# A decoder layer on one core: the recurrent part takes other slots within a step

## The chip, the cores and the metric

The kernel runs on one core of a Trainium2 chip. The core has five engines with a queue of instructions each: TensorE (PE, its weight loads PEld), VectorE (DVE), ScalarE (ACT), GpSimd (POOL) and SyncE (SP, which here only starts DMAs). The metric is the device time of one launch in microseconds (us). Every engine works through its own list strictly in order; semaphores are the only tie between the lists.

## The reference

For 16 sequences of 256 tokens by 256 channels the layer computes three sublayers, each added to its input and followed by a layer norm over the channels (float32 throughout):

- **The recurrent part.** The first axis of x is the time of this sublayer, so sequence l mixes with sequence l-1: k, v and r are projections of `mu*x + (1-mu)*x_prev`. With ek = exp(k), two decayed sums run over l: of ek (state Sd) and of ek·v (state Sn). The output is sigmoid(r)·num/den, with den = Sd + exp(u)·ek and num likewise, and then a projection W_out.
- **Cross attention** with 16 heads of 16 channels, 256 queries by 256 keys in each sequence. Keys and values come from a context of 192 channels.
- **A mixture of experts**: a router picks 4 of 16 experts for each token (2 of 4 groups first), and one shared expert works on all tokens.

## The kernel before

The kernel is software-pipelined by hand over *steps* s = -2 to 15 (one sequence enters per step), and each step has eight *slots* g = 0 to 7. In step s, sequence b = s+2 is in the recurrent part, a = s+1 is finished there and gets its norm, its queries and its keys, sequence s is in attention (two heads in each slot), and t = s-1 goes through the attention's output, the router and the shared expert. Each engine's function `slot(s, g)` (GpSimd: `step(s)`) writes down what it does in which order; nothing else sets an order.

In every slot TensorE does the scores of two heads two slots ahead (L735), turns the probabilities of two heads (L562, `turn_probs(n, 0)` early and `turn_probs(n, 1)` late in the slot), and in even slots multiplies values (L756). VectorE clips the scores and takes their maximum (L1255, L1257); ScalarE takes the exponentials (L1011) and copies the turned probabilities (L1019). `turn_probs(n, 0)` waits for the copy of the pair before, which ScalarE does last in the slot before.

Around this stand, in step s: `context_v(s)` at the end of slot 1, `project_out(a)` at the end of slot 2, `context_k(a)` in slot 3, `turn_x1(a)` in slot 4, `project_q(a)` in slot 5, and the recurrent projections `first_part(b, 0)`, `(b, 1)`, `(b, 2)` of k, v and r at the end of slot 5, and in slots 6 and 7. All of them use one PSUM bank, bM, so each waits until the reader of the one before has read it. The readers are `exp_k` (ScalarE, slot 5), `weigh_k` (VectorE, ek·v, L1227, slot 6), `tanh_r` (ScalarE, slot 7, L972), `copy_v`, `add_x` (VectorE, slot 2), `copy_k`, `copy_x1` and `copy_q` (ScalarE, L1003, slot 5). The bank also takes the router's positions in slot 7 (L680 to L686), which come before the shared expert's last matmul (L692); that one needs `shared_hidden(t, 1)` of VectorE.

VectorE also has the reciprocals of den (L1232: one half in slot 0, one in slot 1), `finish_wkv(a)` in slot 1 (L1236, the second reciprocal, L1240), two sets of moments in slot 2, two norms in slot 3 (L1186) and the router in slots 5 to 7 (L1291 to L1349). `finish_wkv` and `sums` work on the same tiles den and num.

GpSimd does in a step, in this order: rows sent by indirect DMA (`send(s-2, ...)`, L1656, four parts), `rsqrt(1, t)`, `rsqrt(0, a)`, `add_bo(a)`, then `mixes(b)` (L1617 to L1625, seven operations) and `sums(b)` (L1633 to L1644, eight operations, after `weigh_k(b)`).

SyncE's list holds among others `load_turned(s+3)` in slot 4 (it waits for `mixes(s+2)`, whose input it overwrites), and `fetch(i)`, which brings in the rows of an expert's block (L468). From slot 6 of step 11 each slot also works through one pair of expert blocks (`turn_rows`, `gate_up`, `turn_hidden`, `down`); after step 15 only these are left. Steps 10 and 15 hold `plan`, `tables` and `locate` (VectorE), which lay out the blocks.

## Time and profile before

| what | value |
|---|---|
| median of 3 runs (lowest, highest) | 1176.91 us (1175.49, 1190.68) |
| the profiled execution's own time | 1172.92 us |
| its span, first to last instruction | 1171.1 us |
| PE, PEld busy | 1048.4 us (90%), 806.5 us (69%) |
| DVE busy | 846.3 us (72%) |
| ACT busy | 651.9 us (56%) |
| POOL busy | 573.5 us (49%) |
| DMA: 135.47 MB | 116 GB/s on the mean |
| chain that ended last, by engine | PE 58%, DVE 23%, issue 6%, ACT 5%, POOL 4%, DMA 2% |

Busy shares are averages over a span with several stages: the attention steps up to about 630 us, the steps in which attention and expert blocks share the slots (its last scores start at 899.2 us), and the expert blocks and the combination behind them. Matmuls overlap, and their ends are modelled, so lengths are best read from one start to the next. PE and PEld are two sides of one engine; DVE is VectorE, ACT ScalarE, POOL GpSimd. "Idle before" is the time in which the engine had nothing to do, with what ended it.

### The profile page before, as it was taken

The page shows a single profiled execution, that of the slowest core. Times are in us where ns is not written, and L with a number is a line of the kernel's source. Part 1 is how long each engine was busy: PE and PEld are TensorE (multiplying, and loading weights), DVE is VectorE, ACT ScalarE, POOL GpSimd, SP SyncE. Part 2 cuts the span into 40 slices and gives each one's busy share as a digit, 9 for nine tenths or more (in the row PEclk, how much of TensorE's full clock was granted, in tenths as well). Part 3 has the DMA queues.
Part 4 walks back from the last instruction along what each step waited for, and adds up shares of the span by engine and source line. Part 5 has one row for each costly group of instructions (what it writes and reads, how often), then busy time and mean ns, then how long its engine had stood idle before and what let it go on. Part 6 is the DMA issues. An engine that isn't in the chain of part 4 may idle for free.

```text
span 1171.1 us, 21336 instructions
## 1 busy us (share of the span) xinstructions
PE 1048.4 (90%) x6580; PEld 806.5 (69%) x6580; DVE 846.3 (72%) x1706; ACT 651.9 (56%) x1924; POOL 573.5 (49%) x567
## 2 busy tenths in 40 slices
PE   3688999999999999999887999999999999999780
PEld 2465767767677676676665877877777778777670
DVE  2466798898898988989895756656555363667676
ACT  0257666666666567665564666666767344444220
POOL 5643547548465474563645153251202022777475
PEclk8879999999999999999898999999999999999895
DMA  9504224153241431112102223222223355888444
GB/s 260 189 4 142 84 86 142 56 168 111 95 169 56 142 102 37 53 53 90 54 27 80 81 89 99 92 70 85 87 82 102 97 172 176 250 264 272 136 140 131
DMA packets 110525, 135.47 MB, mean 116 GB/s; under 512 B 10176, under 2 KB 98128, under 8 KB 110416
## 3 DMA queue, kind: packets, MB, share of 16 engines
q1 hardware_dynamic: 98896, 102.63, 27.8%
q0 software_dynamic: 11520, 31.47, 8.6%
q8 instruction: 58, 0.95, 0.3%
q14 instruction: 51, 0.42, 0.1%
HBM read 60.66 MB, written 73.40 MB: 114 GB/s over the span
## 4 chain that ended last, share of the span: by engine, by line
PE 58%; DVE 23%; issue 6%; ACT 5%; POOL 4%; DMA 2%; SPq 1%; DVEq 0%; ACTq 0%; POOLq 0%
PE bS L735 8%; PE bT L562 8%; PE bY L792 6%; PE bM L548 6%; DVE Sc L1255 4%; PE bO L756 4%; DVE nmx L1257 3%; PE bU L665 3%; PE bC L835 2%; POOL yg L1680 2%; PE bU L692 2%; PE bM L555 2%; PE bM L596 2%; ACT Sc L1011 2%; PE bU L555 2%
## 5 line engine op out<-in xcount | busy, mean ns | idle before, releaser
L1011 ACT ACTIVATE Sc<-Sc,nmx 128x256 f32<-128x256 f32 x512 | 252.8, 500 | 0.0
L1255 DVE TENSOR_SCALAR Sc<-bS 128x1024 f32<-128x1024 f32 x128 | 155.1, 1212 | 128.6 <-PE bS L735 128.5
L1019 ACT ACTIVATE PT<-bT 128x512 f32<-128x512 f32 x256 | 151.4, 592 | 164.7 <-PE bT L562 163.7
L562 PE MATMUL bT<-idn,Sc 128*128 128x128 f32 x1024 | 167.2, 287 | 10.2 <-ACT PT L1019 9.6
L562 PEld LDWEIGHTS bT<-idn,Sc 128*128 128x128 f32 x1024 | 114.6, 143 | 84.7 <-issue 54.9
L1656 POOL DMA_INDIRECT Xs<-x,slots x120 | 118.8, 990 | 104.6 <-DVE slots L1349 76.3
L1606 POOL TENSOR_TENSOR rstd<-vpe,mhalf 128x2 f32<-128x2 f32 x48 | 34.9, 729 | 267.5 <-DVE vpe L1180 267.0
L1680 POOL DMA_INDIRECT yg<-Ys,yslots x120 | 117.8, 982 | 88.0 <-DMA Ys<-PT 53.5
L1257 DVE TENSOR_REDUCE nmx<-Sc 128x4 f32<-128x1024 f32 x128 | 156.2, 1220 | 4.4
L735 PE MATMUL bS<-KT,QT 32*128 32x256 f32 x1024 | 149.0, 409 | 2.9 <-DVE Sc L1255 2.9
L735 PEld LDWEIGHTS bS<-KT,QT 32*128 32x128 f32 x1024 | 89.4, 188 | 40.2 <-issue 30.8
L548 PE MATMUL bM<-mix,Wp 128*128 128x256 f32 x384 | 98.3, 401 | 19.0 <-POOL mix L1625 8.0
L792 PE MATMUL bY<-W,xbT 128*128 x440 | 104.9, 381 | 3.9 <-DVE Sc L1375 2.8
L1011 ACT ACTIVATION_READ_ACCUMULATOR Sc<-Sc,nmx 128x1 f32 x512 | 99.0, 193 | 0.0
L548 PEld LDWEIGHTS bM<-mix,Wp 128*128 128x128 f32 x384 | 72.9, 200 | 33.3 <-issue 17.1
L792 PEld LDWEIGHTS bY<-W,xbT 128*128 128x128 f32 x440 | 80.3, 190 | 15.4 <-issue 5.9
L1499 DVE SCALAR_TENSOR_TENSOR acc<-yg,wtok,acc 128x256 f32<-128x256 f32 x120 | 58.5, 487 | 17.8 <-DMA yg<-Ys,yslots 14.6
L756 PE MATMUL bO<-PT,Vs 128*32 128x256 f32 x1024 | 70.6, 394 | 0.2 <-issue 0.2
L1366 DVE SCALAR_TENSOR_TENSOR tgb<-tgb,bY 128x256 f32<-128x256 f32 x63 | 26.1, 415 | 58.2 <-ACT tgb L1064 58.2
L1055 ACT ACTIVATE xbT<-bC 128x512 f32<-128x512 f32 x55 | 32.8, 597 | 57.3 <-PE bS L833 32.8
L1625 POOL TENSOR_TENSOR mix<-mix,xTs 128x512 f32<-128x512 f32 x48 | 62.3, 1298 | 3.8
L665 PE MATMUL bU<-ao,W 128*128 128x256 f32 x256 | 60.7, 380 | 0.8 <-DVE stg L1357 0.8
(211 smaller groups left out, 1991.2 us busy)
## 6 DMA issues: line engine op xcount, KB each, us to landing
Xs<-Wo SPq DMA_DIRECT2D x16, 1664.0 KB, 8.2
xb<-Xs SPq DMA_DIRECT2D x152, 128.0 KB, 2.1
Ys<-PT SPq DMA_DIRECT2D x43, 256.0 KB, 3.3
Ys<-yb SPq DMA_DIRECT2D x33, 256.0 KB, 2.2
W<-w SPq DMA_DIRECT2D x4, 1152.0 KB, 11.8
xTs<-xT SPq DMA_DIRECT2D x16, 256.0 KB, 2.9
x<-x SPq DMA_DIRECT2D x16, 256.0 KB, 3.9
Base<-stg SPq DMA_DIRECT2D x15, 256.0 KB
```

The lines of the kernel that those rows point to most:

```text
L548: last = mm(dst[:, m, :], w[:, j, m * P:(m + 1) * P], src[:, j, :], start=(j == 0), stop=(j == n - 1))
L562: last = pe.transpose(dst[:, j, t * P:(t + 1) * P], src[:, t, j * P:(j + 1) * P], idn[:, :])
L665: last = mm(N[:, w, :], W13[:, j, c, w, :], x2T[:, j, :], start=(j == 0), stop=(j == ND - 1))
L735: last = mm(cut[:, m, t, :], QT[r:r + HB, s % 2, odd, j, t * P:(t + 1) * P], KT[r:r + HB, s % 2, j, :], start=True, stop=True)
L756: last = mm(cols(bO)[HB * c:HB * (c + 1), i, :], v, PT[:, (QUAD * q + c) % RING, k, :], start=(m == 0 and k == 0), stop=(m == 1 and k == N ...
L792: last = mm(cols(gu_bank(i))[:, b, :], xbT[:, i % 2, j, b, :], wj[:, bass.ds(w[b], 2 * F)], start=(j == 0), stop=(j == ND - 1))
L1011: last = fn(Sc[:, n % 3, m, t, :], Sc[:, n % 3, m, t, :], ACT.Exp, bias=nmx[:, n % 3, m, t:t + 1], accum_out=rs[:, s % 2, t, h:h + 1])
L1019: fn(flat(PT[:, h % RING]), bT[:, :], ACT.Copy).then_inc(a_pt.sem, 1)
L1255: ts(Sc[:, n % 3].rearrange("p m t k -> p (m t k)"), flat(bS[:, :, :]), CLAMP, -CLAMP, ALU.min, ALU.max).then_inc(d_clip.sem, 1)
L1257: dve.tensor_reduce(flat(nmx[:, n % 3]), Sc[:, n % 3].rearrange("p m t k -> p (m t) k"), AX.X, ALU.max, negate=True).then_inc(d_max.sem, 1)
L1656: pool.indirect_dma_start(Xs[EPOCH_OF[s].k], bass.IndirectOffsetOnAxis(ap=slots[:, s % 2, q:q + 1], axis=0), x2[:, s % 2, q // TOPK, :], N ...
L1680: pool.indirect_dma_start(yg[:, j % AHEAD, k, :], None, Ys[e.k], bass.IndirectOffsetOnAxis(ap=yslots[:, l, q:q + 1], axis=0)).then_inc(s_y ...
```

## The change

All of it concerns where things stand within a step; no operation is added or dropped. On TensorE, k goes from the end of slot 5 to the end of slot 0, v from slot 6 to slot 1, r from slot 7 to slot 6; `context_v` now waits for `weigh_k(s+2)`. On ScalarE `exp_k` goes to the end of slot 0 and `tanh_r` to slot 6. On VectorE `weigh_k` goes from slot 6 to slot 1, behind `finish_wkv(a)`; both reciprocals go to slot 4 of the step before, in one piece. On GpSimd `mixes(b)` goes to the head of the step, `sums(b)` behind `rsqrt(0, a)`, and two of the four sends and `add_bo` behind the sums; `sums` gets a wait for `project_out(a)`, which reads num.

```diff
 first_part(s, 0):
-                        pe.wait_ge(a_q.sem, a_q.at(s - 1))
+                        pe.wait_ge(a_thr.sem, a_thr.at(s - 1))
+                    if s >= 4:
+                        pe.wait_ge(d_slots.sem, d_slots.at(s - 4))
+                    if s - 2 in PLANS:
+                        pe.wait_ge(d_plan.sem, d_plan.at(PLANS[s - 2].k, 1))
 first_part(s, 2):
-                    pe.wait_ge(d_ekv.sem, d_ekv.at(s))
+                    if s:
+                        pe.wait_ge(a_q.sem, a_q.at(s - 1))
+                    else:
+                        pe.wait_ge(d_ekv.sem, d_ekv.at(s))
 context_v(s):
+                if s + 2 < L:
+                    pe.wait_ge(d_ekv.sem, d_ekv.at(s + 2))
+                else:
                     pe.wait_ge(d_slots.sem, d_slots.at(s - 2))
...
 project_out(s):
+                else:
+                    pe.wait_ge(d_ekv.sem, d_ekv.at(1))
 TensorE, slot(s, g):
+                if B and g == 1:
+                    first_part(b, 1)
                 if B and g == 6:
-                    first_part(b, 1)
-                if B and g == 7:
                     first_part(b, 2)
...
+                if B and g == 0:
+                    first_part(b, 0)
                 if 0 <= s < L and g == 1:
                     context_v(s)
...
-                if B and g == 5:
-                    first_part(b, 0)
 ScalarE, slot(s, g):
-                if B and g == 7:
+                if B and g == 6:
                     tanh_r(b)
...
+                if B and g == 0:
+                    exp_k(b)
-                if B and g == 5:
-                    exp_k(b)
 VectorE:
+            def invert(s):
+                dve.wait_ge(g_den.sem, g_den.at(s))
+                for j in range(ND):
+                    dve.reciprocal(den[:, j, :], den[:, j, :]).then_inc(d_rden.sem, 1)
 finish_wkv(s):
-                invert(s, 1)
 slot(s, g):
-                if A and g == 0:
-                    invert(a, 0)
                 if A and g == 1:
                     finish_wkv(a)
+                if B and g == 1:
+                    weigh_k(b)
+                if B and g == 4:
+                    invert(b)
-                if B and g == 6:
-                    weigh_k(b)
 GpSimd, sums(s):
+                if s:
+                    pool.wait_ge(p_wout.sem, p_wout.at(s - 1))
 step(s):
+                if B:
+                    mixes(b)
                 if T:
                     rsqrt(1, t)
+                send(s - 2, 0)
+                if A:
+                    rsqrt(0, a)
+                if B:
+                    sums(b)
                 send(s - 2, 1)
                 if A:
                     add_bo(a)
                 send(s - 2, 2)
                 send(s - 2, 3)
```

## Rows read from the trace of the kernel before

**Rows 1.** Busy time by slot, step 8: stretch, length, each engine, clock, DMA.

```profile
437.59:441.00 3.41, 3.41 (x36) 2.09 (x35) 3.34 (x7) 1.65 (x6) 2.20 (x3) 1.00 0.32 115
441.00:446.55 5.55, 5.13 (x30) 3.59 (x29) 5.51 (x7) 5.16 (x17) 0.00 (x0) 1.00 0.08 27
...
453.24:459.06 5.82, 4.47 (x29) 3.42 (x29) 5.60 (x13) 2.93 (x10) 3.44 (x4) 1.00 0.13 45
...
463.53:470.93 7.40, 7.40 (x42) 5.86 (x41) 6.04 (x10) 5.40 (x18) 7.08 (x7) 1.00 0.05 19
470.93:477.62 6.69, 6.69 (x49) 4.75 (x48) 6.16 (x14) 4.38 (x13) 4.08 (x5) 1.00 0.49 148
477.62:485.29 7.67, 7.09 (x43) 5.64 (x42) 7.46 (x19) 4.02 (x12) 7.43 (x7) 1.00 0.01 2
sum 47.70, PE 45.36 PEld 33.43 DVE 43.02 ACT 31.62 POOL 28.13; mean PE 5.67 PEld 4.18 DVE 5.38 ACT 3.95 POOL 3.52
```

**Rows 2.** Timeline, VectorE and TensorE, slot 1: start, duration, instruction.

```profile
443.01 1.16 DVE L1255 TENSOR_SCALAR Sc<-bS 128x1024 f32<-128x1024 f32 x1
445.94 0.68 DVE L1236 SCALAR_TENSOR_TENSOR wkv<-wkv 128x512 f32<-128x512 f32 x1
444.72 1.89 PE L596 MATMUL bM<-Wc,cT 96*128 96x256 f32 x8
```

**Rows 3.** Timeline, TensorE and ScalarE, slots 5 and 6.

```profile
469.00 1.99 PE L548 MATMUL bM<-mix,Wp 128*128 128x256 f32 x8
471.99 0.66 PE L562 MATMUL bT<-idn,Sc 128*128 128x128 f32 x4
467.02 1.93 ACT L1003 ACTIVATE QT<-bM,qb,mask 128x256 f32<-128x256 f32 x4 [1.13 <-PE bM L548]
470.80 0.59 ACT L1019 ACTIVATE PT<-bT 128x512 f32<-128x512 f32 x1
```

**Rows 4.** Timeline, TensorE and VectorE, slot 7.

```profile
483.37 1.99 PE L692 MATMUL bU<-W,stg 128*128 128x256 f32 x8 [0.33 <-DVE stg L1357]
480.07 1.20 DVE L1255 TENSOR_SCALAR Sc<-bS 128x1024 f32<-128x1024 f32 x1
```

**Rows 5.** VectorE, first operation of slot 5 (timeline); all reciprocals, grouped by line.

```profile
464.71 1.23 DVE L1255 TENSOR_SCALAR Sc<-bS 128x1024 f32<-128x1024 f32 x1 [2.00 <-PE bS L735]
L1232 DVE RECIPROCAL wkv<-wkv 128x256 f32<-128x256 f32 x32 | 55.8, 1744 | 0.3 <-POOL wkv L1637 0.3
```

**Rows 6.** Timeline: weigh_k of step 8, and the last of the sums behind it.

```profile
475.29 0.68 DVE L1227 TENSOR_TENSOR wkv<-wkv,bM 128x512 f32<-128x512 f32 x1
484.24 1.28 POOL L1644 TENSOR_TENSOR wkv<-wkv 128x512 f32<-128x512 f32 x1
```

**Rows 7.** Timeline, VectorE: router operations in step 8, and one in step 10.

```profile
467.11 0.71 DVE L1291 TENSOR_SCALAR sc<-gth 128x32 f32<-128x32 f32 x1
467.96 1.25 DVE L1293 TENSOR_TENSOR pair<-sc 128x16 f32<-128x16 f32 x1
576.52 0.17 DVE L1293 TENSOR_TENSOR pair<-sc 128x16 f32<-128x16 f32 x1
```

**Rows 8.** The norms, grouped by line: busy us, mean ns; idle before.

```profile
L1186 DVE TENSOR_SCALAR x<-x,mv,rstd 128x256 f32<-128x256 f32 x64 | 22.2, 408 | 0.8 <-POOL rstd L1606 0.8
```

**Rows 9.** TensorE in slot 0 of step 1 (timeline), and the stretch behind.

```profile
103.78 0.70 PE L562 MATMUL bT<-idn,Sc 128*128 128x128 f32 x4 [1.72 <-ACT PT L1019]
104.00:107.60 3.60, 3.60 (x26) 1.74 (x24) 2.24 (x2) 2.56 (x9) 1.85 (x2) 0.53 0.02 5
```

**Rows 10.** Busy time in steps 10 and 11, columns as in rows 1.

```profile
532.99:590.89 57.90, 50.47 (x314) 36.38 (x313) 53.09 (x108) 31.92 (x99) 30.01 (x28) 0.91 0.21 72
590.89:652.83 61.94, 53.85 (x347) 40.67 (x347) 45.16 (x83) 34.44 (x105) 29.15 (x29) 0.92 0.18 55
```

**Rows 11.** Timeline, step 11: SyncE's first fetches, TensorE's first turn of them.

```profile
626.98 5.93 SPq L468 DMA_DIRECT2D xb<-Xs  x6
630.61 1.12 PE L774 MATMUL bC<-idn,xb 128*128 128x128 f32 x4 [6.33 <-DMA xb<-Xs]
```

More of the change, by code:

```diff
@@ L583, in first_part @@
                     pe.wait_ge(g_mix.sem, g_mix.at(s, 3))
-                    pe.wait_ge(d_ekv.sem, d_ekv.at(s))
+                    if s:
+                        pe.wait_ge(a_q.sem, a_q.at(s - 1))
+                    else:
+                        pe.wait_ge(d_ekv.sem, d_ekv.at(s))
                     proj(M, Wp[:, WR], mix[:, 2], ND).then_inc(p_kvr.sem, 1)
             def context_v(s):
-                if s >= 2:
+                if s + 2 < L:
+                    pe.wait_ge(d_ekv.sem, d_ekv.at(s + 2))
+                else:
                     pe.wait_ge(d_slots.sem, d_slots.at(s - 2))
-                if s + 1 < L:
-                    pe.wait_ge(a_thr.sem, a_thr.at(s + 1))
-                if s in PLANS:
-                    pe.wait_ge(d_plan.sem, d_plan.at(PLANS[s].k, 1))
+                    if s + 1 < L:
+                        pe.wait_ge(a_thr.sem, a_thr.at(s + 1))
                 for t in range(NT):
@@ L1227, in weigh_k @@
                 tt(ekv, ek, M, ALU.mult).then_inc(d_ekv.sem, 1)
-            def invert(s, j):
-                if j == 0:
-                    dve.wait_ge(g_den.sem, g_den.at(s))
-                dve.reciprocal(den[:, j, :], den[:, j, :]).then_inc(d_rden.sem, 1)
+            def invert(s):
+                dve.wait_ge(g_den.sem, g_den.at(s))
+                for j in range(ND):
+                    dve.reciprocal(den[:, j, :], den[:, j, :]).then_inc(d_rden.sem, 1)
             def finish_wkv(s):
@@ L1687, in step @@
                 A, B, T = 0 <= a < L, 0 <= b < L, 0 <= t < L
-                send(s - 2, 0)
+                if B:
+                    mixes(b)
                 if T:
                     rsqrt(1, t)
+                send(s - 2, 0)
[3 more added lines that the diff above has]
+                    sums(b)
                 send(s - 2, 1)
                 if A:
-                    rsqrt(0, a)
                     add_bo(a)
                 send(s - 2, 2)
-                if B:
-                    mixes(b)
                 send(s - 2, 3)
-                if B:
-                    sums(b)
             pool.iota(numb[:, :], [[1, 2 * E]], base=0, channel_multiplier=0, allow_small_or_imprecise_dtypes=True).then_inc(s_numb, 1)
```

## The prediction

> **What bounds the kernel now.** The page's chain of waits comes first: 58% of it is TensorE and 23% VectorE, spread over many lines, so no single wait decides. Next I cut one attention step into its eight slots. Steps 2 to 9 repeat to within 0.02 us, so step 8 stands for them [rows 1]: 47.70 us, of which TensorE is busy 45.36. The 2.34 without it lie in slot 1 (0.42), slot 3 (1.35) and slot 7 (0.58); the other five slots are dense. So here a projection is worth its length wherever it stands, and moving one gains nothing by itself. What can change is the 2.34: the move can close these holes or open others. VectorE is busy 43.02 of the 47.70, so it is nearly as full, and ScalarE (31.62) and GpSimd (28.13) matter only by the moment at which they deliver. Steps 10 and 11 have more holes: 7.4 and 8.1 us [rows 10], 6.33 of the latter in one wait for an expert's rows [rows 11].
>
> **The parts, step by step.** I write one step anew from step 8's lengths, beginning at slot 0.
>
> *Slots 0 and 1.* Slot 0 gets k: 3.41 + 1.93 = 5.34 (k takes 1.93 from its start to the next slot's [rows 3, 1]). Slot 1 gets v, 1.83, the pitch of an equal product [rows 2, 1]. The 0.42 hole there was a wait for ScalarE after a short slot, and a longer slot 0 covers it; `exp_k` is done before v is reached. The new wait is `context_v`: it overwrites v's bank, so it follows `weigh_k`, and that stands on VectorE behind clip, maximum, `ao` and `finish_wkv`. VectorE's clip starts 1.18 after the slot does (464.71 against 463.53 [rows 5, 1]). From a clip to the first operation of `finish_wkv` is 445.94 - 443.01 = 2.93 [rows 2]; then come that operation, the product behind it and `weigh_k`, three of 0.68 [rows 2, 6], and some 0.1 of signalling: 5.08. `context_v` thus starts at 5.34 + 1.18 + 5.08 = 11.60. TensorE is ready at 5.34 + 5.13 = 10.47 (5.13 is the slot's own work [rows 1]; v comes in and `context_v` itself stands outside). It waits 1.1. With 1.83 for `context_v`, slot 2 starts at 13.43 instead of 8.96. That is 4.47 later, for 3.76 of moved work: **0.7 lost**. Queued behind that wait are the scores of slot 2, for which VectorE waits in turn.
>
> *Slots 2 and 3* keep their lengths. The hole of 1.35 in slot 3 hangs on `project_out`, `add_x`, the moments, clip, maximum and norm, one after the other, and none of them is shortened.
>
> *Slot 4* gets both reciprocals, 2 x 1.744 = 3.5 [rows 5]. VectorE idles 2.00 before slot 5's clip [rows 5], so that clip is 1.5 late. It is made good at once: GpSimd no longer runs `mixes` beside the router's first part, where one operation takes 1.25 and in step 10, with nothing beside it, 0.17 [rows 7]. I cost the reciprocals at nothing; without this cover they would cost the 1.5.
>
> *Slots 5 to 7.* Slot 5 loses k: 7.40 - 1.93 = 5.47. But slot 6's first turn waits for ScalarE's last copy of slot 5, and that stands behind `copy_q`, which hangs on `project_q` and does not move: the copy ends at 470.80 + 0.59 = 471.39, the turn ran at 471.99 [rows 3]. Now TensorE is there at 463.53 + 5.47 + 1.06 = 470.06 and can go at 471.5. It wins 0.46 of k's 1.93. The rest of slot 6 is as long with r as it was with v, so slot 7 starts 13.63 after slot 5 (14.09 before). In slot 7 TensorE without r would need 7.09 - 1.83 = 5.26, but its last matmul waits for VectorE: the clip 1.18 in, 483.37 - 480.07 = 3.30 from there to that matmul [rows 4], 1.92 to the next slot: 6.40. Slots 5 to 7 take 20.03 instead of 21.76: 1.73 less, where 3.76 of work has left. **2.0 lost.**
>
> So a step of the steady kind takes 47.70 + 0.7 + 2.0 = 50.4.
>
> *Covers.* `mixes` at the head of a step cost TensorE nothing: GpSimd works 28.1 of 47.7, and after `rsqrt(0, a)` early in slot 3 it has the sums (9.5, from `weigh_k`'s end to the end of the last of them [rows 6]), three pairs of sends and `add_bo`, so `mixes` start about the end of slot 6 and k is wanted at the end of the next slot 0. Were GpSimd some 6 us later, k would wait. Sends and `add_bo` are later, too; their readers stand in slot 2 of the next step and, on SyncE, in `load_rows`, whose data are wanted there. With that cover gone `add_x` would wait in slot 2 for its rows, on the path that sets slot 3.
>
> *Outside the steady steps.* Step 11 gains. There `fetch` stands on SyncE behind `load_turned(14)`, which waits for `mixes(13)`; now these are done at the step's head, the fetch leaves before slot 3, and the 6.33 of rows 11 go, with some of the half clock behind (the step's mean clock is 0.92 [rows 10]). With slot 1's 0.7 lost I take -7; the ends are -5 and -8. Step 10 is filled by the planning on VectorE (53.09 of 57.90 [rows 10]), so k and r leave slots that don't get shorter by it: +3, ends -1 and +4. Step 1 has a wait of 1.72 in slot 0 [rows 9] that the longer slot closes partly: +2, ends 0 and 3. At the start `project_out(0)` now comes after `weigh_k(1)`, and so after five operations of `mixes(1)` that stand behind the sums of sequence 0, up to 5 x 1.28 = 6.4 [rows 6]. Before, k of sequence 1 waited for them instead, later and partly beside other work. I take +4; ends 0 and +6.4. Steps 12 and 13 are dense with expert work, which fills every one of these waits: 0.
>
> **Sum:** 8 x 2.74 = 21.9 for steps 2 to 9, +2 +4 +3 -7: +24 on the profiled execution's 1172.92, so 1197. The median of the runs, 1176.91, lies 4 above that execution; the forecast on its scale is **1201 us**. That is 2.0% more, and 2% (23.5 us) is about what a measurement of this kernel can tell from no change, so it lies on the line.
>
> **A rule against the change.** The sums now run beside the norms of slot 3, on which the turn of x2 waits. A norm takes 0.408 in the mean and none stands out [rows 8], but none of them ran beside such work before. A scaling by constants did: 0.71 for a tiny tile [rows 7]. So the norms could be held up, too. I take nothing, since 256 columns in 0.408 is no faster than 512 columns in 0.68 [rows 2]. The Trainium skill (SBUF - State Buffer, Who interferes with whom) says that `tensor_scalar` can enter a two-port mode, in which GpSimd and VectorE exclude one another for a whole instruction; by it the sum would be that of rival 3, and no row here shows it for this form.
>
> **The rivals.**
> 1. *The forecast*, 0.48: +24.
> 2. *TensorE's clock falls in the new holes*, 0.17. In step 1 a hole of 1.72 was followed by 3.6 us at a mean of 0.53 of the full 2.4 GHz, nearly all at 1.2 GHz [rows 9]; holes of 1.35 in step 8 left it at 1.00 [rows 1]. Slots 6 and 7 now have one of 1.4 and a thin slot after it. A fall costs about half of those 3.6. In ten steps: +17, so 1218. Against it: no hole is over 1.4.
> 3. *The norms are blocked by the sums*, 0.08: each pair waits out one GpSimd operation of 1.28 [rows 6], over 11 steps: +14, so 1215.
> 4. *Not slower*, 0.17: VectorE's collisions were the real limit of slots 5 to 7. If the router, now freed of `mixes`, brings all of the slots' work forward by more than the two new waits cost, the steady steps stay at 47.7 or below and step 11's gain stands alone: 1170. For it: VectorE is 90% full, and 0.58 of slot 7 hung on it. Against: TensorE is dense without it. It decides from the point at which the steady step is no longer than 47.7; TensorE's own 45.36 is the floor, 19 less over eight steps, which would be 1151.
> 5. *Half of it*: one of the new waits isn't there because what I put in front of it ends earlier, 0.10: 1189. That k or v stay late because `mixes` do, so that the change does not do what it says, is in here; GpSimd's spare time speaks against it.
>
> Range: rivals 2 and 3 above, 4 below, and the bounds of the unknown terms (start -4 to +2.4, step 10 -4 to +1) around the forecast: 1172 to 1224. The likeliest case by itself spans 1190 to 1212. Chances: slower by over 2% is half of the forecast and nearly all of rivals 2 and 3, 0.49; faster by over 2% is a third of rival 4, 0.06; within 2%, 0.45.
>
> **What would show it.** In the profile after: steady steps of about 50.4 us; a hole of about 1.1 before L596 in slot 1 that ends with VectorE's `weigh_k`; one of about 1.4 before slot 6's first turn that ends with ScalarE's copy; slot 7 ended by VectorE's L1357; the router's L1293 at 0.17; no wait for expert rows in step 11. The forecast is wrong if steady steps are at or under 47.7, if the granted clock falls in them, if slot 3 grows, or if GpSimd's mixes make k wait.

## The result, and the profile after

The changed kernel takes **1260.83 us** in the median (1256.16 to 1265.78), the kernel before, run beside it, 1182.23 (1168.15 to 1192.45): a ratio of **1.0707**, interval 1.0668 to 1.0747. The ratio leaves out the runs of the kernel before that were over 1.5% above its fastest; the two medians alone give 1.0665. The forecast was 1201 with a range of 1172 to 1224. "Slower" was right, but 24 us were forecast and 79 came, and the time lies outside the range.

The profiled execution took 1265.56 us, 92.6 more than that of before. Each step is cut where its first scores start, as the slots are in [rows 1] (these scores are of heads that are worked on two slots later). The difference went here:

| stretch | forecast | measured |
|---|---|---|
| start, steps -1 and 0 | +4 | +18.2 (12.16 of it ahead of the first scores) |
| step 1 | +2 | +7.8 |
| steps 2 to 9 | +21.9 | +66.7 |
| step 10 | +3 | +2.3 |
| step 11 | -7 | -4.8 |
| steps 12 and 13 | 0 | +1.5 |
| behind the last scores | 0 | +0.8 |

From the profile's pages: the changed kernel's busy time by engine, the granted clock in 40 slices (tenths of full speed), first of the changed kernel, then of the kernel before, and the group of the norms in the changed kernel (busy us, mean ns; idle before), which answers to [rows 8].

```profile
PE 1098.9 (87%) x6580; PEld 835.5 (66%) x6580; DVE 845.4 (67%) x1706; ACT 656.8 (52%) x1924; POOL 572.9 (45%) x567
...
PEclk9677997989889898889998999999999999999995
PEclk8879999999999999999898999999999999999895
...
L1195 DVE TENSOR_SCALAR x<-x,mv,rstd 128x256 f32<-128x256 f32 x64 | 65.1, 1075 | 0.8 <-POOL rstd L1614 0.8
```

TensorE has the same 6580 matmuls but is busy 1098.9 us instead of 1048.4. The mean granted clock went from 0.963 to 0.927, so the same matmuls take longer. And a norm takes 1.075 us instead of 0.408.

Busy time by slot, step 5 of the changed kernel (stretch, length, then PE, PEld, DVE, ACT and POOL busy, granted clock, DMA share, GB/s), which answers to [rows 1]; then the same columns for steps 2 to 9 together:

```profile
345.45:350.58 5.13, 5.13 (x43) 3.49 (x42) 3.39 (x4) 3.37 (x11) 0.00 (x0) 1.00 0.68 226
350.58:358.81 8.23, 7.06 (x38) 5.14 (x37) 4.93 (x6) 4.03 (x13) 0.00 (x0) 1.00 0.43 131
358.81:365.51 6.70, 6.70 (x50) 4.76 (x49) 4.21 (x8) 3.94 (x14) 0.83 (x2) 1.00 0.11 32
365.51:372.76 7.25, 4.58 (x30) 3.42 (x29) 6.94 (x11) 3.88 (x12) 6.81 (x7) 0.98 0.10 36
372.76:380.27 7.51, 7.51 (x46) 5.06 (x45) 6.99 (x6) 4.35 (x12) 6.89 (x7) 0.57 0.05 17
380.27:385.81 5.54, 5.54 (x33) 4.42 (x32) 4.31 (x12) 2.85 (x7) 4.44 (x7) 1.00 0.55 172
385.81:393.87 8.06, 6.74 (x49) 4.76 (x48) 6.51 (x19) 6.22 (x21) 3.87 (x4) 1.00 0.59 210
393.87:400.29 6.42, 5.29 (x35) 4.12 (x34) 5.02 (x11) 3.42 (x11) 5.20 (x5) 1.00 0.00 0
...
177.45:625.77 448.32, 398.13 (x2498) 287.73 (x2497) 337.00 (x600) 256.62 (x792) 224.44 (x216) 0.92 0.25 83
```

And the same stretch of steps 2 to 9 in the kernel before:

```profile
151.42:532.99 381.57, 362.90 (x2497) 267.48 (x2496) 344.18 (x601) 252.93 (x792) 225.26 (x217) 1.00 0.29 97
```

The last two rows split the loss. TensorE's idle time went from 18.67 to 50.19 us, 31.5 more: these are the new waits. Its busy time went from 362.90 to 398.13, 35.2 more for the same matmuls: that is the clock, 1.00 before and 0.92 after. In step 5, slots 0 and 1 together, slot 2, and slots 5 to 7 together came out at 13.36, 6.70 and 20.02; the forecast had 13.43, 6.69 and 20.03. All that is missing in this step lies in slots 3 and 4: 14.76 where the forecast had 10.29. Timeline rows (start, duration, instruction, idle before and what ended it): slots 3 and 4 in step 8 of the kernel before; the same in step 5 of the changed kernel, with GpSimd beside them; the changed kernel's waits in slots 1 and 6 and the last wait of slot 7 of step 5; and two rows of its start:

```profile
457.69 1.38 DVE L1186 TENSOR_SCALAR x<-x,mv,rstd 128x256 f32<-128x256 f32 x4
...
458.48 0.66 PE L562 MATMUL bU<-idn,x 128*128 128x128 f32 x4 [1.35 <-DVE x L1186]
459.06 1.13 PE L735 MATMUL bS<-KT,QT 32*128 32x256 f32 x8
...
369.95 4.44 DVE L1195 TENSOR_SCALAR x<-x,mv,rstd 128x256 f32<-128x256 f32 x4
...
372.06 0.77 PE L562 MATMUL bU<-idn,x 128*128 128x128 f32 x4 [2.67 <-DVE x L1195]
372.76 2.08 PE L744 MATMUL bS<-KT,QT 32*128 32x256 f32 x8
...
369.48 1.03 POOL L1644 TENSOR_TENSOR wkv<-wkv,eu 128x512 f32<-128x512 f32 x1
370.58 1.27 POOL L1646 TENSOR_TENSOR wkv<-wkv 128x512 f32<-128x512 f32 x1
371.81 1.32 POOL L1647 TENSOR_TENSOR wkv<-wkv 128x512 f32<-128x512 f32 x1
...
356.88 1.99 PE L603 MATMUL bM<-Wc,cT 96*128 96x256 f32 x8 [1.17 <-DVE wkv L1236]
388.27 0.63 PE L562 MATMUL bT<-idn,Sc 128*128 128x128 f32 x4 [1.32 <-ACT PT L1028]
398.37 1.99 PE L701 MATMUL bU<-W,stg 128*128 128x256 f32 x8 [0.35 <-DVE stg L1365]
...
44.01 0.69 DVE L1236 TENSOR_TENSOR wkv<-wkv,bM 128x512 f32<-128x512 f32 x1 [7.92 <-PE bM L548]
...
44.75 3.68 PE L555 MATMUL bM<-Wp,wkv 128*128 128x256 f32 x8 [0.78 <-DVE wkv L1236]
```

Four norms take 4.44 us beside the sums, and 1.38 in the kernel before. The turn of x2 waits 2.67 instead of 1.35, and right behind it the scores of slot 4 take 2.08 instead of 1.13: the clock is at 1.2 GHz there. This comes back in every one of steps 2 to 9; in steps 2, 7 and 8 the clock falls in other slots, too.

### The profile page after: what moved, and what is told of

Read it like the earlier page. It is cut to its first block, busy times and chain, and to the rows that moved or that the text cites. A ratio compares the mean times of both kernels' runs of the same rounds, so it can differ in the third digit from the quotient of the medians.

```text
span 1263.7 us, 21326 instructions
## 1 busy us (share of the span) xinstructions
PE 1098.9 (87%) x6580; PEld 835.5 (66%) x6580; DVE 845.4 (67%) x1706; ACT 656.8 (52%) x1924; POOL 572.9 (45%) x567
## 4 chain that ended last, share of the span: by engine, by line
PE 64%; DVE 15%; issue 6%; POOL 6%; ACT 6%; DMA 2%; SPq 1%; DVEq 0%; POOLq 0%; ACTq 0%
PE bS L744 9%; PE bM L548 9%; PE bT L562 9%; PE bO L765 6%; PE bY L801 5%; POOL yg L1690 4%; DVE Sc L1263 3%; PE bU L674 3%; PE bU L701 3%; DVE x L1195 3%; PE bM L603 2%; ACT Sc L1020 2%; PE bU L555 2%; PE bC L844 2%; PE bM L555 2%
## 5 line engine op out<-in xcount | busy, mean ns | idle before, releaser
L562 PE MATMUL bT<-idn,Sc 128*128 128x128 f32 x1024 | 175.8, 298 | 26.5 <-ACT PT L1028 26.5
L562 PEld LDWEIGHTS bT<-idn,Sc 128*128 128x128 f32 x1024 | 121.1, 149 | 106.3 <-issue 65.2
L744 PE MATMUL bS<-KT,QT 32*128 32x256 f32 x1024 | 157.0, 427 | 8.5 <-DVE Sc L1263 4.7
L744 PEld LDWEIGHTS bS<-KT,QT 32*128 32x128 f32 x1024 | 93.5, 196 | 50.0 <-issue 40.4
L548 PE MATMUL bM<-mix,Wp 128*128 128x256 f32 x384 | 109.5, 436 | 19.3 <-POOL mix L1633 11.0
L548 PEld LDWEIGHTS bM<-mix,Wp 128*128 128x128 f32 x384 | 80.0, 219 | 37.9 <-issue 26.6
L765 PE MATMUL bO<-PT,Vs 128*32 128x256 f32 x1024 | 80.6, 439 | 0.0
L1195 DVE TENSOR_SCALAR x<-x,mv,rstd 128x256 f32<-128x256 f32 x64 | 65.1, 1075 | 0.8 <-POOL rstd L1614 0.8
```

Of the source, the lines that this page charges most:

```text
L548: last = mm(dst[:, m, :], w[:, j, m * P:(m + 1) * P], src[:, j, :], start=(j == 0), stop=(j == n - 1))
L562: last = pe.transpose(dst[:, j, t * P:(t + 1) * P], src[:, t, j * P:(j + 1) * P], idn[:, :])
L744: last = mm(cut[:, m, t, :], QT[r:r + HB, s % 2, odd, j, t * P:(t + 1) * P], KT[r:r + HB, s % 2, j, :], start=True, stop=True)
L765: last = mm(cols(bO)[HB * c:HB * (c + 1), i, :], v, PT[:, (QUAD * q + c) % RING, k, :], start=(m == 0 and k == 0), stop=(m == 1 and k == N ...
L1195: last = ts(dst[:, t, :], src[:, t, :], mv[:, n, t, 0:1], rstd[:, n, t:t + 1], ALU.subtract, ALU.mult)
```

## The experiments

Theory after the result: the three waits that were forecast (slots 1, 6 and 7) cost what they were forecast to cost; the sums block the norms beside them, which doubles slot 3's hole; and that hole takes the clock down.

### First round: what makes slots 3 and 4 long

**The sums after the norms.** Changed kernel with:

```diff
 GpSimd, step(s):
                 if A:
                     rsqrt(0, a)
+                if A and B:
+                    pool.wait_ge(d_x1.sem, d_x1.at(a))
                 if B:
                     sums(b)
```

> The changed kernel; GpSimd starts its sums only after VectorE's last norm of the step is done (it waits on d_x1), so no GpSimd operation runs beside the four norms. Theory (the sums block the norms, and the longer hole before the turn of x2 is what takes the clock down): a norm is back at about 0.41 us, the hole in slot 3 at about 1.35, the clock stays at 1.00 through slots 3 and 4, which together take about 10.3 us instead of 14.8; a steady step takes about 50.3 us instead of 54.85, and the time is about 1205 to 1215 us. Rival (the clock falls for the new holes of slots 1, 6 and 7, not for slot 3's): the hole shrinks by 1.3 us, the clock still falls in every step, a steady step takes about 53.5 and the time is about 1247. Rival (the norms are slow for another reason than the sums): norms stay at 1.07 us and the time at 1261.

Measured: 1240.3 us, 1.0533 times the kernel before (1.0448 to 1.0619; each ratio below is to runs of that kernel on the same chip). Norms at 408 ns in the mean, slot 3's hole 1.35, slots 3 and 4 at 10.3 to 10.4 in four of the eight steps. But the clock fell elsewhere. Timeline, step 8, of this kernel:

```profile
518.09 0.66 PE L562 MATMUL bU<-idn,x 128*128 128x128 f32 x4 [1.35 <-DVE x L1195]
531.15 0.63 PE L562 MATMUL bT<-idn,Sc 128*128 128x128 f32 x4 [1.32 <-ACT PT L1028]
543.25 2.51 PE L701 MATMUL bU<-W,stg 128*128 128x256 f32 x8 [1.63 <-DVE stg L1365]
```

The last row is a product that takes 1.99 at full clock, at the end of slot 7. Over steps 2 to 9 TensorE is busy 389.19 us, still 26.3 more than in the kernel before. So the theory holds for the norms, and the first rival holds for the clock: with slot 3's hole mended it falls in every step still, in slots 6 and 7, where rival 2 of the prediction had put it, and in 0 and 4. The sums that start later also make VectorE late: the reciprocals wait 1.09 for them, and `add_bo` comes to run beside the router. VectorE was busy 8.37 of slot 6's 8.78 us in step 8 (6.51 of 8.06 in the changed kernel's step 5).

**The hole filled.** Changed kernel, steps 1 to 9, ten products without use in slot 3:

```diff
 TensorE, slot(s, g):
+                if 1 <= s <= 9 and g == 3:
+                    for k in range(10):
+                        mm(cols(bC)[:, k // 2 % 2, :],
+                           Wc[:, 0, k % 2, k // 2 % 2 * P:(k // 2 % 2 + 1) * P],
+                           cT[:, a % 2, k % 2, :], start=(k % 2 == 0), stop=(k % 2 == 1))
                 if T and g == 3:
                     t_chunk(t, 3)
```

> The changed kernel with ten more matmuls on TensorE in slot 3 of steps 1 to 9, just before the turn of x2, into a bank that is not in use until step 11 and with a result that nobody reads; by the eight matmuls of the context's keys (1.89 us) they take about 2.4 us of the hole of 2.67. The norms stay blocked and the chain of waits is as it was. Theory: the norms still take 1.07 us each, but the clock stays at 1.00, slots 3 and 4 take about 11.6 instead of 14.8, a steady step about 51.7, and the time is about 1230 us. Rival (the clock falls for the other new holes): it falls as before, the step stays at 54.85 or above, the time at 1261 or a little over.

Measured: 1253.27 us, 1.0632 (1.0547 to 1.0716). The size of the filling was wrong: the eight matmul records of the context's keys are four products, so ten products took 4.48 us, not 2.4. Slots 3, 4 and 7 of step 5 (columns as above):

```profile
359.16:367.73 8.57, 8.57 (x49) 7.19 (x48) 8.26 (x12) 3.87 (x12) 8.05 (x8) 1.00 0.09 33
367.73:372.20 4.47, 4.47 (x45) 3.32 (x44) 3.57 (x4) 3.31 (x10) 4.23 (x5) 1.00 0.00 0
...
385.81:393.72 7.91, 6.78 (x35) 5.20 (x35) 5.02 (x11) 3.42 (x11) 5.20 (x5) 0.78 0.00 0
```

With no idle time before it slot 4 runs at 1.00 and takes 4.47 instead of 7.51, although the norms are as late as ever. So the clock of slot 4 hangs on the hole, not on the lateness. But now the clock falls in slot 7, in every step.

**The same disturbance in the kernel before.** In steps 1 to 14 `idle_ops` does the sum of two weight tiles three times, into a tile that is free until the end of the kernel:

```diff
 GpSimd, step(s):
                     rsqrt(0, a)
+                    if s >= 1:
+                        idle_ops(s - 1)
                     add_bo(a)
```

> The kernel before with three more operations on GpSimd in steps 1 to 14, of the two-tensor kind that takes 1.27 us in the sums, right after the reciprocal root of the first norm, so that they run beside the four norms; their result is not used. Nothing else is moved. Theory: the norms are blocked here too (from 0.41 to about 1 us each), the hole in slot 3 grows from 1.35 to about 2.7, the clock falls to 0.5 after it in every step, a steady step takes about 52.2 instead of 47.7, and the time is about 1225 us. Rival (blocked norms, but the clock needs the other new holes): hole as said, no fall, a step of about 49.0 and about 1196 us. Rival (GpSimd does not block these norms): no change, 1182.

Measured: 1224.32 us, 1.0384 (1.0297 to 1.0471), where the theory said 1225. Timeline, step 5:

```profile
337.41 3.94 POOL L1693 TENSOR_TENSOR yg<-Wo,Wp 128x512 f32<-128x512 f32 x3
...
337.72 4.11 DVE L1187 TENSOR_SCALAR x<-x,mv,rstd 128x256 f32<-128x256 f32 x4
...
340.21 1.11 PE L563 MATMUL bU<-idn,x 128*128 128x128 f32 x4 [3.06 <-DVE x L1187]
```

Three GpSimd operations whose tiles the norms never touch stretch four norms from 1.37 to 4.11, and the turn behind the hole of 3.06 runs at half clock (1.11 instead of 0.66). The trace agrees in its effect with a rule, though it doesn't show which port is at work: by the Trainium skill (SBUF — State Buffer, Who interferes with whom) `tensor_scalar` can take a second port pair that VectorE shares with GpSimd, and whoever comes second is blocked for a whole instruction.

**One move alone.** The kernel before, `mixes(b)` at the head of GpSimd's step:

```diff
 GpSimd, step(s):
+                if B:
+                    mixes(b)
                 send(s - 2, 0)
 ...
                 send(s - 2, 2)
-                if B:
-                    mixes(b)
                 send(s - 2, 3)
```

> The kernel before with one thing alone of the change: GpSimd's mixes stand at the head of its step, ahead of the sends. Theory (the gain of step 11 comes from the sends that no longer wait behind the mixes, so that the first fetch of the experts' rows starts earlier): the wait of 6.33 us in step 11 goes, the rest stays, and the time is 6 to 11 us shorter, about 1173 us. Rival (that gain needs the other moves): the wait stays and the time too.

Measured: 1189.37 us, 1.011 (1.0071 to 1.015): slower. Step 11 went from 61.94 to 53.24 and step 10 from 57.90 to 55.02, so the gain comes from this move alone, as forecast. But steps 2 to 9 took 23 us more. Timeline, one router operation in the kernel before (step 8, slot 0) and in this one (step 4, slot 0), and slot 3 of step 4 in this one:

```profile
438.08 0.17 DVE L1349 SCALAR_TENSOR_TENSOR slots<-eids,spots 128x8 uint32<-128x8 f32 x1
...
255.19 0.98 DVE L1349 SCALAR_TENSOR_TENSOR slots<-eids,spots 128x8 uint32<-128x8 f32 x1
...
276.29 0.99 PE L562 MATMUL bU<-idn,x 128*128 128x128 f32 x4 [1.88 <-DVE x L1186]
```

That operation on eight columns takes 0.17 in the kernel before and 0.98 beside the mixes. VectorE comes to slot 3 half a microsecond later, and the hole there is 1.88 instead of 1.35 in five of the eight steps. The clock falls behind that hole in steps 3, 4 and 9 and holds behind it in steps 5 and 7. In the other three steps, where slot 3's hole is 1.35, it falls in slot 1 (steps 2, 6 and 8), and in step 6 in slot 4 as well. The theory had left VectorE's new company out, for this move as the prediction had for the whole.

### Second round: where the clock falls

**r back in slot 7**, on the kernel of e1; ScalarE's `tanh_r(b)` moves likewise:

```diff
 TensorE, slot(s, g):
-                if B and g == 6:
+                if B and g == 7:
                     first_part(b, 2)
```

> The kernel of e1 (sums after the norms) with r's projection and its tanh back in slot 7. In e1 slot 3's hole was 1.35 again and the clock held in slots 3 and 4 of most steps, but fell in slots 6 and 7 instead. Theory (the clock falls where the holes of a stretch add up, and what is left in e1 is that of slots 6 and 7): the hole of 1.32 in slot 6 goes, slot 7's is about 0.6 as in the kernel before, the clock holds through nearly all of steps 2 to 9, a steady step takes about 48.4 us, and the time is about 1190 us. Rival (the holes of slots 1 and 3, 1.17 and 1.35, are enough): the holes of slots 6 and 7 go, the clock falls in another place of each step, a step takes about 51 and the time is about 1210.

Measured: 1230.6 us, 1.0447 (1.039 to 1.0504); steps of 51.8 to 53.5. Slot 7's hole went (0.25). The wait of slot 6's first turn stayed at 1.32: it belongs to ScalarE's copy behind `copy_q`, and k's leaving slot 5 uncovered it, not r's coming. In five of the eight steps a second wait came behind it, for VectorE. The clock fell in slots 4 and 6, in all but one of the eight steps. That one is step 7, with waits of 1.32 and 2.15 in slot 6. Slots 6 and 7 of that step by busy time:

```profile
471.39:480.14 8.75, 5.28 (x42) 3.38 (x41) 8.27 (x28) 5.62 (x20) 6.86 (x8) 1.00 0.60 190
480.14:487.31 7.17, 6.92 (x43) 5.56 (x42) 5.77 (x13) 4.02 (x12) 3.41 (x3) 1.00 0.43 153
```

The theory was half wrong: it had put both holes down to r. The rival came nearer.

**Norms of x2 ahead of the clip** in slot 3: alone (e6), and with the mixes first as in e4 (e7).

```diff
 VectorE, slot(s, g):
+                if T and g == 3:
+                    norm(1, t, x2[:, t % 2], x2[:, t % 2], d_x2)
                 if 0 <= n + 2 < PAIRS:
                     clip(n + 2)
 ...
-                if T and g == 3:
-                    norm(1, t, x2[:, t % 2], x2[:, t % 2], d_x2)
```

> The kernel before with one edit: in slot 3 VectorE does the two norms of x2 ahead of the clip instead of behind the clip and the max. Theory (slot 3's hole of 1.35 is the norm behind 2.45 us of clip and max, and the clip has time): the hole goes, a steady step takes about 46.4 us instead of 47.7, the clock holds, and the time is about 1170 us. Rival (the clip, 0.8 us later, makes the next scores or the exponentials late): a hole of the same size in slot 4, no change, 1183.

Measured: 1177.7 us, 1.0002 (0.9966 to 1.0038). The rival came: slot 3's hole is gone, and a turn in slot 4 waits instead; a step takes 47.70 as before, and the clock falls once in steps 2 to 9 (step 7). Timeline, step 5:

```profile
325.12 0.63 PE L562 MATMUL bT<-idn,Sc 128*128 128x128 f32 x4 [1.52 <-ACT PT L1019]
```

> The kernel of e4 (before, with the mixes at the head of GpSimd's step) with the norms of x2 ahead of the clip as well. In e4 the waits of steps 10 and 11 went (11.6 us), but VectorE came to slot 3 half a microsecond later, the hole there grew to 1.88, and the clock fell in most of steps 2 to 9. Theory (that hole is what took the clock in e4): without it the clock holds, a steady step takes about 46.4 us, and the time is about 1160 us. Rival (the clock falls for what the mixes do elsewhere): it falls in steps 2 to 9 as in e4 and the time is about 1177.

Measured: 1168.19 us, 0.9909 (0.9866 to 0.9953). The mixes stand as in e4, and the clock is at 1.00 in every slot of steps 2 to 9 (slot 3's hole 0.18, slot 4's 1.27); step 11 keeps its gain. A step takes 47.87, not the 46.4 expected, since a hole came up in slot 4 as in e6. So with the norms ahead e4's falls are gone, as the theory said; how three of them came to lie in slot 1 the runs don't show.

**The start as before.** Changed kernel, step -1 alone in the old order:

```diff
 TensorE, slot(s, g) (ScalarE, VectorE and GpSimd likewise):
-                if B and g == 1:
+                if B and g == (6 if s == -1 else 1):
                     first_part(b, 1)
 project_out(s):
-                else:
-                    pe.wait_ge(d_ekv.sem, d_ekv.at(1))
```

> The changed kernel with the moved parts of step -1 alone in their old places (k, v, r of step 1 in slots 5 to 7, mixes and sums of step 1 at the end of GpSimd's step, reciprocals of step 0 behind the folded bias). Theory (the first scores come 12 us later in the changed kernel because out-projection 0 waits behind mixes, k, v and weighing of step 1): the first scores start at about 48.5 us instead of 60.7, the rest is as in the changed kernel, and the time is about 1249 us. Rival (the work is only shifted: k, v and r of step 1 then lengthen steps -1 and 0 by as much): no change, 1261.

Measured: 1255.94 us, 1.0676 (1.0628 to 1.0724). The first scores start at 48.79 as the theory said, but step 0 is 8.2 longer than in the changed kernel. Timeline, slot 0 of step 0:

```profile
66.95 3.72 PE L548 MATMUL bM<-mix,Wp 128*128 128x256 f32 x8 [7.29 <-POOL mix L1635]
```

k of sequence 2 waits for mixes that stand behind the sums of sequence 1. To the end of step 0 the profile gains 3.9 of 18.2. My reading of the rest, which no run tests, is the price of an earlier pipeline: GpSimd's fifteen operations for the next sequence must be done once before the first step can run in the new order.

### Third round: mending, and one wait alone

**The waits closed by order.** The kernel of e1, with e6's norms, and:

```diff
 VectorE, slot 1 (s >= 0):
+                    weigh_k(b)
                     finish_wkv(a)
-                    weigh_k(b)
 ScalarE, slots 3, 5 and 6:
+                    copy_probs(n, 1)
                     exps(n + 1, 1)
-                    copy_probs(n, 1)
```

> The changed kernel, all of its moves kept, with its new waits closed by order alone: GpSimd's sums after the norms (as in e1), the norms of x2 ahead of the clip in slot 3 (as in e6), the weighing of k ahead of the rest of wkv in slot 1, and in ScalarE's slots 3, 5 and 6 the copy of the second turned probabilities ahead of the second pair of exponentials. Theory (the change loses by its new waits and by the clock that these take down, not by the moves themselves): slot 1's hole is about 0.5, those of slots 3, 4, 6 and 7 about 0.3 each, the clock holds in steps 2 to 9, a steady step takes about 47 us, less than the 47.7 of the kernel before; the later first scores stay, and the time is about 1190 us. Rival (the clock falls for the moved work itself, whatever the waits): it falls in every step, a step takes about 50 and the time is about 1215.

Measured: 1228.27 us, 1.0375 (1.0299 to 1.045). The holes of slots 1 and 3 were 0.34 and 0, less than expected, those of slots 4 and 5 0.54 and 0.36. But slots 6 and 7 had 2.3 and 2.4, and the clock fell in slots 0 and 7. Timeline, slot 6 of step 4:

```profile
313.42 1.99 PE L674 MATMUL bU<-ao,W 128*128 128x256 f32 x8 [1.97 <-DVE stg L1368]
```

VectorE is late there: its reciprocals wait 2.34 for the sums, and its router works beside `add_bo` and the mixes, all of which e1's wait had moved later. This did not tell the theory from the rival.

**One wait more in the kernel before**, steps 1 to 9, slot 1 (in e12 the wait is for `d_ao.at(s - 1)` instead):

```diff
             def context_v(s):
+                if 1 <= s <= 9:
+                    pe.wait_ge(d_max.sem, d_max.at(8 * s + 3))
```

> The kernel before with one wait more on TensorE: in steps 1 to 9 the context's values in slot 1 start only after VectorE's max of that slot, about 0.75 us later; this is the hole that the change made in slot 1, alone. Theory (the kernel before stands close to where the clock falls: in e4 half a microsecond more in slot 3 was enough): the clock falls in most of steps 2 to 9, a step takes about 51 us instead of 47.7, and the time is about 1208 us. Rival (a hole of this size costs itself alone): steps of 48.45, and about 1189 us.

Measured: 1225.48 us, 1.0336 (1.0247 to 1.0425). Timeline of slot 1 of step 4, and below it slots 1 and 2 by busy time:

```profile
270.34 3.78 PE L598 MATMUL bM<-Wc,cT 96*128 96x256 f32 x8 [0.61 <-DVE nmx L1259]
```

```profile
265.85:274.05 8.20, 7.18 (x29) 4.70 (x28) 7.95 (x8) 5.15 (x17) 0.00 (x0) 0.77 0.69 228
274.05:283.84 9.79, 9.79 (x50) 6.71 (x49) 4.30 (x8) 3.94 (x14) 0.90 (x2) 0.67 0.00 0
```

A wait of **0.6 us** in each step, the only edit, costs 48.1 us over the eight steps: 4.5 of idle time and 43.6 of clock. In every one of them slots 1 and 2 run below 1.00; in the step shown the matmul that waited takes 3.78 instead of 1.89. In steps 4, 5, 8 and 9 slot 4 falls as well, behind the old hole of 1.34. So in the kernel before one wait shorter than any that the change brings to slots 1, 3 and 6 is enough. In the changed kernel, though, the wait of 1.17 at the same place leaves slots 1 and 2 at 1.00 in all eight steps: it is not the size of a wait alone that decides.

> The kernel before with one wait more on TensorE, as in e10, but longer: in steps 1 to 9 the context's values in slot 1 start only after VectorE's product of the outputs in that slot, about 1.3 us later, the size of the hole that the change made in slot 6. Theory: the clock falls in every step of 2 to 9, a step takes about 52 us, and the time is about 1217 us. Rival (costs itself alone): steps of 49.0, and about 1194 us.

Measured: 1236.28 us, 1.0443 (1.0368 to 1.0519); steps of 53.6 and 55.7 by turns, slots 1 and 2 below full clock in each. Above the theory's 1217, since a fall cost about 5.7 a step, not 3.

**The best version found**: e7 with ScalarE's copy ahead of the second exponentials in slot 3 (`copy_probs(n, 1)` moved as in e9, in that slot alone, up to step 10).

> The kernel of e7 (before, with the mixes first and the norms of x2 ahead of the clip) with one more edit: in slot 3 ScalarE copies the second turned probabilities ahead of the second pair of exponentials. In e7 the hole of slot 3 had moved to slot 4 (1.27 us, waiting for that copy, which stood behind four exponentials). Theory: that hole shrinks to about 0.3, a steady step takes about 46.9 us instead of 47.87, the clock holds, and the time is about 1158 us. Rival (the exponentials, 0.6 us later, make the next turn late): the hole moves again, 1168.

Measured: **1162.83 us**, 0.9833 (0.9772 to 0.9894), faster than both kernels. Timeline, slots 4 and 5 of step 5:

```profile
320.89 0.63 PE L562 MATMUL bT<-idn,Sc 128*128 128x128 f32 x4 [0.29 <-ACT PT L1019]
325.76 0.63 PE L562 MATMUL bT<-idn,Sc 128*128 128x128 f32 x4 [0.29 <-ACT PT L1019]
```

The hole of 1.27 is down to 0.29, a like one came up in slot 5, a step takes 47.30 in place of the 46.9 expected, and but for one fall in step 7 the clock stays at 1.00 in steps 2 to 9.

### Fourth round: what was still open

**e9 without its wait for the norms:**

```diff
 GpSimd, step(s):
-                if A and B:
-                    pool.wait_ge(d_x1.sem, d_x1.at(a))
                 if B:
                     sums(b)
```

> The kernel of e9 without the wait of the sums for the norms: the changed kernel with the norms of x2 ahead of the clip in slot 3, the weighing of k ahead of the rest of wkv in slot 1, and the copy of the second turned probabilities ahead of the second pair of exponentials in slots 3, 5 and 6. In e9 the sums, and the mixes behind them, came later on GpSimd and ran beside the router on VectorE in slots 5 to 7, where the holes grew to 2.3 and 2.4. Theory (those collisions, not the moved work, kept the clock down in e9): the holes of slots 6 and 7 stay under 1.2, the clock holds in most of steps 2 to 9, a step takes about 48.5 us, and the time is about 1198 us. Rival (the clock falls for the moved work wherever the waits are): steps of about 52 and about 1226 us.

Measured: 1209.86 us, 1.0233 (1.0143 to 1.0324), between the two. Slot 6's hole is 0.34 and slot 7's 1.2 in all steps but the first of the eight, so what made VectorE late in e9 is gone. But the norms of x1 are still blocked (the two take 2.73 us), and slot 4 has the hole now. Timeline, step 5:

```profile
339.60 2.73 DVE L1198 TENSOR_SCALAR x<-x,mv,rstd 128x256 f32<-128x256 f32 x2
...
342.39 0.66 PE L562 MATMUL bM<-idn,x 128*128 128x128 f32 x4 [1.32 <-DVE x L1198]
```

Order alone, all moves kept, takes the ratio from 1.0707 to 1.0233. The clock falls in slot 4 or 7 of every step, behind the holes that are left, where the theory had it hold in most. Whether the moves would cost nothing with these closed as well wasn't tried.

**A short wait in slot 5 instead**, kernel before, steps 1 to 9:

```diff
 TensorE, slot(s, g):
+                if 1 <= s <= 9 and g == 5:
+                    pe.wait_ge(d_clip.sem, d_clip.at(n + 2))
                 if A and g == 5:
                     project_q(a)
```

> The kernel before with one wait more on TensorE, of the size of that of e10 but in slot 5: in steps 1 to 9 q's projection starts only after VectorE's clip of that slot, about 0.85 us later. In e10 a wait of 0.6 in slot 1 took the clock down in every step, while slot 3's own hole of 1.35 did not. Theory one (what decides is how much the holes of a step come to): the clock falls here too, a step takes about 51.5 us, about 1218 us. Theory two (what decides is where the hole stands, slot 1 being short of dense work around it): the clock holds, the wait costs itself, a step of about 48.6, and about 1191 us.

Measured: 1197.18 us, 1.0116 (1.0028 to 1.0204), nearer to the second theory but not by its mechanism. Busy time of slots 3 and 4, first of step 4, then of step 5:

```profile
279.61:285.43 5.82, 4.47 (x30) 3.43 (x29) 5.61 (x13) 2.93 (x10) 3.44 (x4) 1.00 0.13 45
285.43:289.90 4.47, 4.47 (x45) 3.31 (x44) 2.45 (x3) 4.14 (x13) 3.89 (x5) 1.00 0.10 31
...
328.32:334.13 5.81, 4.47 (x30) 3.42 (x29) 5.59 (x13) 2.92 (x10) 3.45 (x4) 1.00 0.15 49
334.13:340.17 6.04, 6.04 (x45) 4.20 (x44) 2.45 (x3) 4.87 (x15) 5.39 (x6) 0.72 0.12 43
```

Same code, same hole of 1.35 in slot 3; in step 4 the clock holds behind it, in step 5 it falls. From step 3 to step 9 steps of 50.27 and 48.70 take turns. The added wait of 0.74 in slot 5 costs itself each time, and the clock falls behind the *old* hole, which the kernel before bears in steps 2 to 9 of its trace. So neither the sum of the holes nor the place of one decides by itself.

One limit holds for all of this: each kernel was profiled in one execution. For the kernel before that was one with a mean granted clock of 0.963; over all its executions the mean lies between 0.942 and 0.968, and no trace shows whether steps 2 to 9 keep the clock in the others.

The runs side by side, steps 2 to 9, per step: TensorE's idle time, and how much longer than in the kernel before it was busy with the same matmuls (e2, with more matmuls, is left out). Differences under 0.3 in the last but one column are no fall: steps at 1.00 throughout read 0.25 longer in e11 and 0.18 shorter in e6.

| kernel | idle, us | longer busy, us | time ratio |
|---|---|---|---|
| before | 2.33 | 0 | 1 |
| e11 | 1.71 | 0.4 | 0.983 |
| e7 | 2.38 | 0.1 | 0.991 |
| e6 | 2.52 | 0.0 | 1.000 |
| e4 | 2.61 | 2.6 | 1.011 |
| e10 | 2.90 | 5.4 | 1.034 |
| e14 | 3.07 | 1.4 | 1.012 |
| e12 | 3.54 | 5.7 | 1.044 |
| e13 | 3.86 | 2.4 | 1.023 |
| e3 | 4.07 | 2.4 | 1.038 |
| e5 | 4.98 | 2.2 | 1.045 |
| e1 | 5.82 | 3.3 | 1.053 |
| e9 | 5.98 | 3.2 | 1.038 |
| after | 6.27 | 4.4 | 1.071 |
| e8 | 6.27 | 4.0 | 1.068 |

The kernels that keep the clock, but for a single fall in e6 and in e11, are those with the least idle time. Among the others the loss does not follow the idle time: e10 with 2.90 loses more than after with 6.27. Nor does a step's own idle time decide: in e4, steps 5 and 7 keep the clock with 2.8 us of idle time, and steps 6 and 8 lose it with 2.3.

## Why the prediction was wrong

- *Slots 0 and 1, +0.7, and slots 5 to 7, +2.0: right.* Slots 0 and 1 took 13.36 (13.43 forecast), slots 5 to 7 20.02 (20.03). Each wait stood where it was put and had the releaser that was named: 1.17 before `context_v`, from `weigh_k`; 1.32 before slot 6's first turn, from ScalarE's copy; slot 7 closed by the shared expert's L1365 at 6.42 (6.40 forecast), behind a wait of 0.78 for ScalarE's copy earlier in the slot that the sum had not named. In steps 2 to 9 slot 0 has no idle time, so k never waited for the mixes. The router's operation that [rows 7] show at 1.25 took 0.17 in slot 5, and that slot 5.54 (5.47 forecast). In the changed kernel slot 4 is so long that late reciprocals could not show; in e2, with slot 4 at 4.47, slot 5 still takes 5.55, so they cost nothing, as argued.
- *Slots 2 and 3 "keep their lengths", "none of them is shortened": the step that failed first.* It looked for what gets shorter and put down at nothing what gets longer. The norms are on slot 3's path, and the sums now run beside them. The prediction named this as a rule against the change and refused it, because 256 columns in 0.408 did not look like a faster mode; e1 and e3 showed the blocking (0.41 in e1 with the sums behind the norms; 0.88 in e3 and 1.075 in the changed kernel with GpSimd work beside). As rival 3 said, the pair of x2 waits out about one operation: slot 3's hole grew by 1.32 a step, against the 1.28 there. It had 0.08.
- *The clock, which the sum put at nothing: the step that cost most.* It was rival 2 with 0.17. It came, but in the changed kernel behind slot 3's hole of 2.67, which rival 2 did not name, and only in e1 where rival 2 had put it; e1, with the norms unblocked, still took 1240, outside the range, and 26.3 us of that are the clock's in steps 2 to 9. The argument against it, "no hole is over 1.4", took 1.35 us in a steady step as proof that such a hole is harmless. It was only proof for that step: e10 lost the clock with a wait of 0.6 and e14 behind that same 1.35. The price was put at half of 3.6 us, so 1.7 a step; in the changed kernel it is 35.2 us over eight steps, 4.4 each, against 10.6 for the longer wait in slot 3.
- *The rivals together.* They were added as alternatives. They are a chain: the blocked norms make the hole, the hole costs the clock. A case of both was not among the cases, so the range ended at 1224. At their own prices both would have given 1201 + 17 + 14 = 1232; the rest up to 1261 is mostly the price of the clock and the start.
- *The start, +4 with an end of +6.4: mis-sized, +18.2.* `project_out(0)` comes 12.04 later (44.75 against 32.71): it waits for `weigh_k(1)`, and that for two products of 3.75 at low clock, an exponential between them, and mixes behind the sums. The sum counted GpSimd's five operations and left out what TensorE and ScalarE do behind them. The +6.1 between the first scores and step 1 was in no term.
- *Step 1, +2 with an end of +3: mis-sized, +7.8.* Its wait of 1.72 in slot 0 shrank to 0.48, as argued. But its idle time grew by 3.0 in all, by the waits of steps 2 to 9, and its matmuls took 4.8 longer, with the clock down in slots 0, 4 and 6.
- *Step 10, +3, and step 11, -7*: +2.3 and -4.8. The fetch wait of [rows 11] went, by the mixes' move alone as e4 shows (-8.7 there); in the changed kernel the new waits and the clock took some back. *Steps 12 and 13, 0*: +1.5, a hole of 0.65 in slot 3 from the blocked norms in place of none.

In one line: of the 66.7 us of steps 2 to 9, 8 x 2.67 = 21.4 are the forecast's waits; 8 x 4.47 = 35.8 are slots 3 and 4 (10.6 of them the longer wait, the rest the clock); 9.5 are further falls of the clock in steps 2, 7 and 8.

## What to carry to other kernels

Before moving an engine's work, list what it will run beside, not only whom it waits for: GpSimd work on other tiles stretched VectorE's norms to two and a half times their length. In a kernel whose clock holds in every pass, do not price a new TensorE wait at its own length; compare with a pass of the same trace in which the clock fell, and let the range hold the case in which each pass loses it. A wait is best removed by putting its producer ahead in its own engine's list: two such edits and one on GpSimd made this kernel 1.7% faster, while moving the waiting work made it 7% slower.

## What the runs showed of the hardware

- TensorE's clock can fall at a wait of 0.6 us, in every pass (e10: 5.4 us a step), while a wait of 1.17 at the same place in the changed kernel, and one of 1.35 in slot 3 of the kernel before, leave it alone; and the same hole in the same code can be harmless in one pass and followed by 1.2 GHz in the next (e14). What decides between them stays open. The Trainium skill (TensorE: Matmul & The Clock Gate, HAM oscillation — how this bites in real kernels) tells of a kernel that loses the clock once in each pass of its loop to a wait in it, there a wait for a DMA; the changed kernel does so in eight steps out of eight, behind a wait of 2.67 for VectorE.
- Norms of 256 columns, `tensor_scalar` with a mean and a factor for each partition, are blocked by GpSimd's `tensor_tensor` beside them although they show no higher speed when alone: 0.408 us alone, 1.075 beside the sums. VectorE's operations on two SBUF tiles are held up as well, even a small one: 0.17 alone and 0.98 beside the mixes for eight columns (e4).
- Taking the idle time away by useless products keeps the clock up where they stand (e2, slot 4 at 1.00 in place of 0.57), but there it falls at a later hole of the same step (slot 7, 0.78).
